# Second attention stage: the output product in three fp32r passes instead of one fp32 product

**Profile.** One profiled execution on the slowest core, in us unless ns is written; L12 is line 12 of the kernel. 1 busy time (PEld: TensorE's weight loads), 2 busy tenths in 40 slices (PEclk: granted clock), 3 DMA queues, 4 the chain that ended last, 5 costly groups with the idle time before them and its releaser, 6 DMA issues.

```text
span 4729.5 us, 120507 instructions
## 1 busy us (share of the span) xinstructions
PE 4506.5 (95%) x33712; PEld 3517.7 (74%) x33712; DVE 3590.9 (76%) x14136; ACT 3450.1 (73%) x11475; POOL 3706.0 (78%) x5602
## 2 busy tenths in 40 slices
PE   8999799999999999999999999999999999999997
PEld 5666577777777777777777777777777777777775
DVE  5666478778778787778787777787777877788876
ACT  4555477777777777777777777778777777777775
POOL 4444488888878888878888888888888888888885
PEclk9999799999999999999999999999999999999999
DMA  1000000000000000000000000000000000000000
GB/s 72 0 0 0 2 13 2 2 2 2 9 17 2 2 2 2 10 17 2 2 2 2 9 17 2 2 2 2 9 17 2 2 2 2 11 2 2 2 2 19
DMA packets 8896, 31.39 MB, mean 7 GB/s; under 512 B 704, under 2 KB 5568, under 8 KB 7232
## 3 DMA queue, kind: packets, MB, share of 16 engines
q1 hardware_dynamic: 8256, 23.92, 1.4%
HBM read 21.82 MB, written 2.10 MB: 5 GB/s over the span
## 4 chain that ended last, share of the span: by engine, by line
PE 50%; POOL 24%; issue 14%; DVE 7%; ACT 4%; DVEq 1%; POOLq 0%; DMA 0%; ACTq 0%; SPq 0%
POOL pp L1185 8%; POOL qkr L1212 7%; PE TN L584 5%; PE TN L678 4%; PE QY L627 4%; DVE qkx L852 4%; PE OO L643 4%; POOL qks L1201 3%; PE SS L571 3%; PE QY L558 3%; PE FF L659 3%; PE TN L680 3%; PE OO L522 2%; PE TN L505 2%; PE QY L559 2%
## 5 line engine op out<-in xcount | busy, mean ns | idle before, releaser
L1125 ACT ACTIVATE pp<-pp,nb 128x128 f32<-128x128 f32 (+1 forms) x3072 | 1235.6, 404 | 454.2 <-DVE nb L929 454.2
L1201 POOL TENSOR_TENSOR qks<-qkx,sinw 128x512 f32<-128x512 f32 x768 | 980.7, 1277 | 646.0 <-DVE qkx L852 632.5
L1212 POOL TENSOR_TENSOR qkr<-qkc,qks 128x512 f32<-128x512 f32 x768 | 982.5, 1279 | 3.9
L929 DVE CUSTOM_DVE_ANT_0 pp<-SS,cst,rq 128x128 f32<-128x128 f32 (+1 forms) x3072 | 938.7, 361 | 19.3 <-PE TN L584 10.2
L1185 POOL TENSOR_SCALAR pp<-pp,rec 128x160 f32<-128x160 f32 (+1 forms) x2304 | 861.6, 392 | 0.0
L1070 ACT ACTIVATE pt<-TN 128x512 f32<-128x512 f32 x768 | 457.4, 596 | 361.3 <-PE TN L584 356.6
L851 DVE TENSOR_TENSOR qkc<-QY,cosw 128x512 f32<-128x512 f32 x768 | 528.6, 688 | 165.6 <-PE QY L560 148.5
L826 DVE STREAM_TRANSPOSE pt<-pp 32x64 f32<-32x64 f32 x768 | 182.8, 238 | 571.3 <-POOL pp L1185 567.6
L1125 ACT ACTIVATION_READ_ACCUMULATOR pp<-pp,nb 128x1 f32 x3072 | 577.6, 188 | 0.0
L852 DVE STREAM_SHUFFLE qkx<-QY 128x512 f32<-128x512 f32 x768 | 563.8, 734 | 0.0
L1075 ACT ACTIVATE sq<-QY 128x512 f32<-128x512 f32 x768 | 456.0, 594 | 137.7 <-DVE qkx L852 137.4
(11 more groups left out here) (154 smaller groups left out, 10751.8 us busy)
## 6 DMA issues: line engine op xcount, KB each, us to landing
wa<-in_attn_w SPq DMA_DIRECT2D x6, 1538.0 KB, 7.2
wf<-in_ffn_w SPq DMA_DIRECT2D x6, 512.0 KB, 3.7
wf<-in_ffn_w SPq DMA_DIRECT2D x6, 388.0 KB, 4.4
stream<-in_x SPq DMA_DIRECT2D x4, 512.0 KB, 12.3
out_y<-skip SPq DMA_DIRECT2D x4, 512.0 KB, 3.6
toep<-in_toeplitz SPq DMA_DIRECT2D x1, 1536.0 KB, 10.8
cst<-in_consts SPq DMA_DIRECT2D x1, 1296.5 KB, 7.5
wf<-in_ffn_w SPq DMA_DIRECT2D x6, 192.5 KB, 2.5
```

The source lines that it names most:

```text
L929: last = v.tensor_tensor_reduce(pp[:, par, i, lo:hi], SS[:, i, lo:hi], cst[:, C_LOCAL + lo:C_LOCAL + hi], rq[:, par, k:k + 1], BIG, ALU.ad ...
L1125: last = a(pp[:, par, i, lo:hi], pp[:, par, i, lo:hi], ACT.Exp, bias=nb[:, par, k:k + 1], scale=-1.0, accum_out=psum[:, par, k:k + 1])
L1201: g.tensor_tensor(qks[:, p % 2, :], qkx[:, p % 2, :], sinw[:, :], ALU.mult).then_inc(qks_ready, 1)
L1212: g.tensor_tensor(qkr[:, par, :], qkc[:, par, :], qks[:, par, :], ALU.add).then_inc(qkr_ready, 1)
```

**Old kernel.**

| what | before |
|---|---|
| median of 3 runs | 4743.21 us (4741.79 to 4745.37) |
| profiled execution: its own time, its span | 4731.31 us, 4729.5 us |
| TensorE busy | 4506.5 us (95%) |
| VectorE busy | 3590.9 us (76%) |
| ScalarE busy | 3450.1 us (73%) |
| GpSimd busy | 3706.0 us (78%) |
| chain that ended last | PE 50%, POOL 24%, issue 14%, DVE 7%, ACT 4% |

**Task.**

```python
for i in range(6):
    x = attn_layer(shift_tokens(x), Wqkv[i], q_scale[i], k_scale[i], Wo[i]) + x
    x = ffn_layer(shift_tokens(x), ln_g[i], ln_b[i], W1[i], b1[i], W2[i], b2[i]) + x

def attn_layer(x, Wqkv, qs, ksc, Wo):       # 16 heads of 64, windows of 32 keys
    q, k, v = split(x @ Wqkv)
    q, k = rotary(l2norm(q) * qs), rotary(l2norm(k) * ksc)
    out = local_attention(q, k, v)          # softmax over the own and the former window
    out = out.transpose(0, 2, 1, 3).reshape(b, n, 1024)
    return out @ Wo                         # 1024 x 128 per layer
```

**Change tried.** The eight chunks of `Wo` are split once per layer: ScalarE copies two chunks to `woh` (fp32r) in each of the steps p = 1 to 4 of a layer's first sequence, and GpSimd subtracts to give `wor`. VectorE evacuates the attention's result twice: a copy to `aoh` (fp32r) and then, after a wait for that copy, a subtraction `OO - aoh` to `aor`. The output product becomes three fp32r passes for each chunk. The result's buffer, two sequences deep before, is one sequence deep in each of its two parts, and `y_done` counts steps instead of sequences. The load of the next layer's `Wo` waits for the split instead of the last product.

```diff
-        aot = sb("aot", [P, 2, NCH, T])
+        aoh = sb("aoh", [P, NCH, T], F32R)
+        aor = sb("aor", [P, NCH, T], F32R)
+        woh = sb("woh", [P, NCH * P], F32R)
+        wor = sb("wor", [P, NCH * P], F32R)
...
-                sp.wait_ge(y_done, l * B + FIRST)
+                sp.wait_ge(olow_ready, l * 4 + FIRST)
                 sp.dma_start(wf[:, F_O:F_1], ffn_w[l, :, F_O:F_1]).then_inc(wo_in, 16)
...
                 if k1 and 1 <= p <= 4:
-                    if p == 1 and role == "second":
-                        pe.wait_ge(wo_in, l * 16 + 16)
+                    if role == "second":
+                        pe.wait_ge(olow_ready, l * 4 + p + FIRST)
...
                     for c in (2 * p - 2, 2 * p - 1):
-                        last = mm(YY[:, 0:T], wf[:, F_O + c * P:F_O + (c + 1) * P], aot[:, 1 - odd, c, :],
-                                  start=(c == 0), stop=(c == NCH - 1))
-                    if p == 4:
-                        last.then_inc(y_done, 1)
+                        ws = slice(c * P, (c + 1) * P)
+                        mm(YY[:, 0:T], wor[:, ws], aoh[:, c, :], start=(c == 0), stop=False)
+                        mm(YY[:, 0:T], woh[:, ws], aor[:, c, :], start=False, stop=False)
+                        last = mm(YY[:, 0:T], woh[:, ws], aoh[:, c, :], start=False, stop=(c == NCH - 1))
+                    last.then_inc(y_done, 1)
...
                     if c == 0 and k1:
-                        dve.wait_ge(y_done, n - 1 + FIRST)
-                    v.tensor_copy(aot[:, odd if p >= 4 else 1 - odd, c, :], OO[:, 0:T]).then_inc(aot_ready, 1)
+                        dve.wait_ge(y_done, 4 * (n - 1) + FIRST)
+                    v.tensor_copy(aoh[:, c, :], OO[:, 0:T]).then_inc(aoh_ready, 1)
+                    dve.wait_ge(aoh_ready, G - 3 + FIRST)
+                    v.tensor_tensor(aor[:, c, :], OO[:, 0:T], aoh[:, c, :], ALU.subtract).then_inc(aot_ready, 1)
...
+            def osplit(l, n, p, again):        # ScalarE
+                ws = slice((p - 1) * 2 * P, p * 2 * P)
+                act.wait_ge(wo_in, l * 16 + 16)
+                if again:
+                    act.wait_ge(y_done, 4 * (n - 1) + p + FIRST)
+                a(woh[:, ws], wf[:, F_O + (p - 1) * 2 * P:F_O + p * 2 * P], ACT.Copy).then_inc(ohigh_ready, 1)
...
+            def osplit(l, n, p, again):        # GpSimd
+                ws = slice((p - 1) * 2 * P, p * 2 * P)
+                pool.wait_ge(ohigh_ready, l * 4 + p + FIRST)
+                g.tensor_tensor(wor[:, ws], wf[:, F_O + (p - 1) * 2 * P:F_O + p * 2 * P], woh[:, ws], ALU.subtract)\
+                    .then_inc(olow_ready, 1)
...
+                if role == "first" and 1 <= p <= 4:     # at the end of the step, ScalarE and GpSimd each
+                    osplit(l, n, p, k1)
```

More of the change, by code:

```diff
@@ L221, in sequence_kernel @@
         rec_ready = sem("rec_ready")
+        aoh_ready = sem("aoh_ready")
         aot_ready = sem("aot_ready")
@@ L238, in sequence_kernel @@
         vhigh_ready = sem("vhigh_ready")
+        ohigh_ready = sem("ohigh_ready")
         xh_ready = sem("xh_ready")
@@ L257, in sequence_kernel @@
         vlow_ready = sem("vlow_ready")
+        olow_ready = sem("olow_ready")
         xr_ready = sem("xr_ready")
@@ L706, in _ @@
                         max0_ready, pt0_ready, rec0_ready, aot0_ready, x1_ready, tables_ready, clear_ready, v_ready,
-                        qkc_ready, qkx_ready, kr_ready, rq_ready, max_ready, ptp_ready, rec_ready, aot_ready,
+                        qkc_ready, qkx_ready, kr_ready, rq_ready, max_ready, ptp_ready, rec_ready, aoh_ready, aot_ready,
                         xm_ready, xs2_ready, fxn_ready, w1g_ready, b1_ready, fval_ready, xnew_ready, total_ready):
@@ L829, in step @@
                 if k1 and p == 5:
-                    dve.wait_ge(y_done, n + FIRST)
+                    dve.wait_ge(y_done, 4 * n + FIRST)
                     x = slot(stream, at[1])
@@ L959, in _ @@
             a = nc.scalar.activation
-            for own in (dsq_ready, log_ready, rstd_ready, q0_ready, p0_ready, high_ready, vhigh_ready,
+            for own in (dsq_ready, log_ready, rstd_ready, q0_ready, p0_ready, high_ready, vhigh_ready, ohigh_ready,
                         xh_ready, sq_ready, log2_ready, rn_ready, p_ready, pt_ready, fdsq_ready,
@@ L1148, in _ @@
             g = nc.gpsimd
-            for own in (high0_ready, bias0_ready, sc0_ready, low_ready, vlow_ready, xr_ready, qks_ready, qkr_ready, sc_ready,
+            for own in (high0_ready, bias0_ready, sc0_ready, low_ready, vlow_ready, olow_ready, xr_ready, qks_ready, qkr_ready, sc_ready,
                         nr_ready, w1r_ready, fh_ready, sinw_ready):
@@ L1230, in step @@
                         vsplit((l + 1) * 2 + p // 4, p // 4)
+                if role == "first" and 1 <= p <= 4:
+                    osplit(l, n, p, k1)
                 if role == "second" and p == 5:
```

**Predicted.** Second stage: TensorE sets the pace in steps p = 1 to 4, GpSimd in the later ones. 4743 - 45 (product) + 12 (subtraction) + 5 (splitting Wo) = 4715 us; 8 in 10 between 4670 and 4785 us.

**After the run.** Change in run time: -0.49%.

The changed kernel takes 4719.67 us (median of 5 runs, 4716.27 to 4724.12) against 4743.21 us before (now the median of 5 runs, 4737.49 to 4746.44). The ratio is 0.9951, with a 95% interval of 0.9937 to 0.9966, so the change makes the kernel faster by 0.3 to 0.6%. The profiled execution after took 4716.27 us, with a span of 4714.4 us.

A forecast was written before the change was run, and what follows sets the result against it.

The forecast's parts named there:

- one term of the sum: Subtraction on VectorE: 12 us charged for steps where V copies or residual adds at the step's end shorten the gap.
- TensorE's shorter product: Output product, steps p = 1 to 4: 0.86 to about 0.72 us, 54 us over 384 steps, counted as about 45.
- splitting Wo: Four copies and four subtractions a layer in ScalarE and GpSimd: about 5 us more.
- VectorE's idle time: Ahead of the corner transpose VectorE waits 0.77 us for GpSimd; most of the subtraction's 380 us falls in there.
- The step that failed: Subtraction behind VectorE's copy, 0.5 us in each of 768 steps: mostly hidden before the corner transpose, 12 us charged.
- strongest way to the other side: Steps p = 5 to 0: gap too short, 0.25 us stays on the GpSimd loop in 384 steps, 96 us, near 4794 us.

**Why the prediction was right, and where it missed.**

The prediction was 4715 us, in a range from 4670 to 4785 us, with faster as the likeliest; 4719.67 us was measured. The miss of 4.7 us is smaller than the spread of the runs (4716.27 to 4724.12 us), so that it came so close is in part luck: one term of the sum was about half of what was measured.

In what follows a step is the work on one pair of heads, p = 0 to 7 in each sequence, and its length is the time from one start of GpSimd's addition that ends the rotation of Q and K to the next. Regular sequences are the fourth to the fifteenth of a layer.

**The main cause: TensorE's shorter product.** The kernel became faster because the output product takes less time in TensorE's queue, which sets the pace in part of the steps, above all of even sequences: with three passes alone, without the new work on VectorE, it took 35.6 us less. The prediction said that the output product would go from 0.86 to 0.72 us in a step and give about 45 us, of which 5 us would go to splitting Wo: 40 us net. The chain of waits shows 0.71 us. With the three passes and the split of Wo, but without VectorE's subtraction, the kernel took 0.9927 of the time before (0.9910 to 0.9943), 35.6 us less by the medians and 42.7 us less between the first and the last rotation of the profiled executions. So this term held. What the split of Wo cost by itself was not isolated, nor were the shallower buffer and the earlier load of Wo, which that kernel has too. The split looks cheaper than 5 us: the first sequences of layers two to six, where it stands, became 1.5 us shorter in all, and five regular even sequences 3.0 us, which leaves an estimated 1.5 us for it.

**Where the gain shows.** The prediction said that TensorE sets the pace in the steps p = 1 to 4. By the chain of waits of even sequences it does, but the steps p = 1 and 2 did not become shorter: they last 4.86 to 4.88 us before and after. TensorE needed 5.27 us for a step, as the chain of waits before shows between the same piece of two steps:

```profile
2205.29 0.34 PE TN L680 x4
...
2210.56 0.34 PE TN L680 x4
```

So TensorE fell behind by about 0.4 us a step without yet holding up GpSimd, and the debt came due at p = 3 (5.27 to 4.79 us) and p = 5 (5.33 to 5.16 us). An even sequence got 0.59 us shorter, nearly the whole of four savings of 0.15 us. An odd sequence got only 0.35 us from the passes alone.

**Only a little more was to be had there.** A kernel with two passes instead of three, 0.24 us less in a step, gained only another 0.2 us in an even sequence, and 16.8 us in all between the first and the last rotation, where 0.24 us in each of 384 steps would be 92 us. The chain then left TensorE for the loop over VectorE's shuffle and GpSimd.

**VectorE's idle time.** The prediction said that most of the subtraction would fall into VectorE's wait for GpSimd ahead of the corner transpose, which moves a 32x64 piece of the probabilities that GpSimd has just scaled. It did: with the subtraction alone added to the kernel before, that wait fell from 567.6 to 262.8 us, and the regular even sequences did not get slower (0.6 us over 36).

**The step that failed: the place and size of the subtraction's price.** The prediction charged 12 us, for steps in which V copies or residual adds shorten that wait, and its strongest way to the other side was a loss in the steps p = 5 to 0 (4794 us, a sum without its own 5 us for the split). In those steps the subtraction alone changed no mean length by more than 0.05 us. It cost 22.4 us in all (ratio 1.0045, 1.0028 to 1.0062). In the profiled execution, 20.0 us of its price stood in a single step, p = 4 of odd sequences. A V copy stands at the end of this step too, but that is not the reason: p = 4 of even sequences has the same copy and stayed at 5.71 us. In p = 4 of odd sequences the program moves the reciprocals of the row sums to the end of VectorE's step, behind the attention's result, so the subtraction came between. GpSimd's scaling waited 0.63 us for them instead of 0.20 us, 47 times. With the subtraction moved behind the reciprocals in that step alone, the step went back from 8.73 to 8.28 us and the kernel's ratio from 0.9951 to 0.9920. The mean idle time of 0.77 us could not show this step. VectorE idles there too, but ahead of the transpose that follows, behind the reciprocals that GpSimd waits for; in the kernel before:

```profile
2257.34 0.17 DVE L901 RECIPROCAL rec<-psum 128x4 f32<-128x4 f32 x1
...
2259.12 0.24 DVE L826 STREAM_TRANSPOSE pt<-pp 32x64 f32<-32x64 f32 x1 [1.61 <-POOL pp L1185]
```

The subtraction cost about 10 us more than the prediction charged, which is enough to put the measured time above the forecast.

**What to carry to other kernels.**

Idle time of an engine takes new work for free only where it stands: look not at the mean wait but at the order of each engine's program, step by step, for a variant of the step in which something that another engine waits for comes right behind the new instruction. Here one step in 16 took most of the price. Time saved on an engine that fell behind shows where its debt was collected, steps later; and it ends where the next loop, here the one over GpSimd, has its own length.

**What the runs showed of the hardware.**

An fp32 product of 128x128 by 128x256 left two records in the trace, 0.215 us each in the chain (0.86 us for the four records of a step, which the prediction called four passes), and an fp32r pass of the same shape 0.12 us. Three fp32r passes so replaced 0.43 us by 0.355 us, a saving of 17%. The Trainium skill, "FP8 and Floating Point Precision", section "TensorE Precision Notes", says that true fp32 takes four passes through the array; two records of 0.215 us agree with that if each holds two passes, which no run here shows directly.

VectorE's wait for its own copy was cheap: the subtraction began 0.03 us after the copy's end (26.3 us of idle time over 768). But an instruction that waits for the one ahead gives up the overlap that neighbours otherwise have. The reciprocals began 0.33 us after the start of a 0.41 us copy before, and 0.79 us after it with the subtraction between, so an instruction of 0.425 us moved the next by 0.46 us.
